# High parts of the transferred columns made by VectorE, three-pass splitting widened, tower weights loaded last

### Which function is being tuned?

```python
row, col = np.triu_indices(num_fields, k=1)
inner = x[:, row] * x[:, col]
fm = jax.nn.relu(jnp.einsum('bpd,ad->bpa', inner, attn_W) + attn_b)
scores = jnp.einsum('ba,bpa->bp', gnn_feature, fm)
attn = jax.nn.softmax(scores, axis=1)
attn_output = jnp.einsum('bp,bpd->bd', attn, inner) * 100.0
z = jnp.concatenate([gnn_feature, attn_output], axis=1)
h = jnp.concatenate([z, r_gnn_feature], axis=1)
h = jnp.maximum(h @ W_top1 + b_top1, 0.0)
h = jnp.maximum(h @ W_top2 + b_top2, 0.0)
y = h @ W_top3
```

### What does the change do?

In three sets of a block, chunk 0 stays plain, ScalarE makes `high` of chunks 1 to 3, VectorE makes `low` of the same three, and chunks 4 and 5 have `high` from VectorE and `low` by the DMAs. In the fourth set no chunk is plain: ScalarE and VectorE serve chunks 0 to 2, and chunks 3 to 5 have `high` from VectorE and `low` by the DMAs. GpSimd's add no longer waits for ScalarE's `high`. VectorE makes its `high` of odd sets ahead of the `low` of the set before. The tower's weights go into freed slots of `emb` and `fields` and are loaded after the last set's copy; their sums are VectorE's first work after the loop. GpSimd's gather now stands ahead of its `gnn_col` copy. Cut to its core:

```diff
-    PLAIN = CHUNK
-    SPLIT = 2 * HALF - PLAIN
-    BY_ACT = SPLIT - CHUNK
+    SPLIT = 2 * HALF
...
+        w1_home = [(BLOCKS - FINAL_LAG - 3 + k) % EMB_RING for k in range(3)]
+        w2_home = (BLOCKS - FINAL_LAG - 2) % FIELD_RING
...
+        def plain_chunks(s):
+            return 6 if s < WHOLE else (0 if s % BSETS == BSETS - 1 else 1)
+
         def by_dve(s):
-            return SPLIT - 2 * CHUNK + (CHUNK // 2 if s % TSETS >= 2 * BSETS else 0)
+            first = CHUNK * plain_chunks(s)
+            return slice(first, first + 3 * CHUNK)
+
+        def by_dma(s):
+            return slice(by_dve(s).stop, SPLIT)
...
-                sp.dma_start(low[:, s % SPLIT_RING, by_dve(s):SPLIT].bitcast(fp32),
-                             x[:, s % X_RING, PLAIN + by_dve(s):2 * HALF]).then_inc(end_copied[s % SPLIT_RING], 16)
+                sp.dma_start(low[:, s % SPLIT_RING, by_dma(s)].bitcast(fp32),
+                             x[:, s % X_RING, by_dma(s)]).then_inc(end_copied[s % SPLIT_RING], 16)
...
-                if T < 0 and 0 <= s - FIRST_LOAD < TOWER_PARTS:
-                    load_tower(s - FIRST_LOAD)
...
+            for to, source in ((w3, w_top3), (b1, b_top1), (b2, b_top2)):
+                sp.dma_start(to[:, :], source).then_inc(tower_loaded, 16)
+            for k in range(3):
+                sp.wait_ge(final_filled, BLOCKS - FINAL_LAG - 3 + k + 1)
+                sp.dma_start(w1[k], w_top1[P * k:P * (k + 1), :]).then_inc(tower_loaded, 16)
+            sp.wait_ge(final_multiplied, BLOCKS - FINAL_LAG)
+            sp.dma_start(w2, w_top2.rearrange("(k p) n -> p k n", p=P)).then_inc(tower_loaded, 16)
...
                 pool.wait_ge(end_high_made, split(s))
-                pool.wait_ge(high_made, split(s))
-                nc.gpsimd.dma_start(out=low[:, s % SPLIT_RING, by_dve(s):SPLIT].bitcast(fp32),
-                                    in_=high[:, s % SPLIT_RING, by_dve(s):SPLIT].bitcast(fp32),
+                nc.gpsimd.dma_start(out=low[:, s % SPLIT_RING, by_dma(s)].bitcast(fp32),
+                                    in_=high[:, s % SPLIT_RING, by_dma(s)].bitcast(fp32),
...
-                nc.vector.tensor_scalar(high[:, s % SPLIT_RING, BY_ACT:SPLIT], x[:, s % X_RING, PLAIN + BY_ACT:2 * HALF],
+                nc.vector.tensor_scalar(high[:, s % SPLIT_RING, by_dma(s)], x[:, s % X_RING, by_dma(s)],
...
                 if e + 3 < SETS:
                     product(e + 3)
+                    end_high(e + 3)
                 if e + 2 < SETS:
                     remainder(e + 2)
                 if t == 0 and T >= 1:
                     softmax_scale(T - 1)
-                if e + 3 < SETS:
-                    end_high(e + 3)
...
-                if e == FIRST_LOAD + TOWER_PARTS + 4:
-                    dve.wait_ge(tower_loaded, 16 * TOWER_PARTS)
...
             T = TILES - 1
+            dve.wait_ge(tower_loaded, 16 * TOWER_PARTS)
+            nc.vector.tensor_tensor(w1[0], w1[0], w1[2], ALU.add).then_inc(w1_summed, 1)
+            nc.vector.tensor_scalar(w1[1], w1[1], 100.0, None, ALU.mult).then_inc(w1_summed, 1)
...
-                nc.scalar.activation(high[:, s % SPLIT_RING, 0:BY_ACT], x[:, s % X_RING, PLAIN:PLAIN + BY_ACT],
+                nc.scalar.activation(high[:, s % SPLIT_RING, by_dve(s)], x[:, s % X_RING, by_dve(s)],
...
-                whole = 3 if s < WHOLE else 1
+                whole = min(3, plain_chunks(s))
...
-                    for c in range(1, 3):
+                    for c in range(whole, 3):
...
-                    if c == 1:
+                    if CHUNK * (3 + c) == by_dma(s).start:
                         pe.wait_ge(end_made[s % SPLIT_RING], 16 * split_uses(s))
```

More of the change, by code:

```diff
@@ L56, in dlrm_tower_kernel @@
     DIAG_PARTS = TSETS // DIAG_PART
-    TOWER_PARTS, FIRST_LOAD = 10, 16
+    TOWER_PARTS = 7
     AHEAD = 9
@@ L91, in dlrm_tower_kernel @@
         attn_bias = sb("attn_bias", [P, 1])
-        w1 = sb("w1", [P, 3, HIDDEN1])
-        w2 = sb("w2", [P, HIDDEN1 // P, HIDDEN2])
         w3 = sb("w3", [P, HIDDEN2 // P])
@@ L100, in dlrm_tower_kernel @@
         last_result = sb("last_result", [1, P])
+        w1_home = [(BLOCKS - FINAL_LAG - 3 + k) % EMB_RING for k in range(3)]
+        w2_home = (BLOCKS - FINAL_LAG - 2) % FIELD_RING
+        w1 = [emb[:, place, :, :].rearrange("p m n -> p (m n)") for place in w1_home]
+        w2 = fields[:, w2_home:w2_home + 2, :, :].rearrange("p a b w -> p (a b w)")[
+            :, 0:HIDDEN1 // P * HIDDEN2].rearrange("p (k n) -> p k n", k=HIDDEN1 // P)
         x_flat = x[:, :, :].rearrange("p s n -> p (s n)")
@@ L269, in fill_diag @@
                                      diag_filled[part % 2], 16)
[L271 to L281, removed]
             for s in range(WHOLE, SETS):
@@ L355, in _ @@
                 end_remainder(s)
-                if (s + 2) % BSETS == 0 and s + 2 < SETS:
-                    set_columns((s + 2) // BSETS)
                 for ahead in (2 * s + 4, 2 * s + 5) if 2 * s + 5 <= s + AHEAD else (s + AHEAD,):
@@ L364, in _ @@
                         gather_set(ahead, gathered[n % EMB_SEMS])
+                if (s + 2) % BSETS == 0 and s + 2 < SETS:
+                    set_columns((s + 2) // BSETS)
                 if s % TSETS == 2 * BSETS and s // TSETS + 1 < TILES:
@@ L422, in remainder @@
                     dve.wait_ge(main_done, 2 * (s - SPLIT_RING) + 2)
-                nc.vector.tensor_tensor(low[:, s % SPLIT_RING, 0:by_dve(s)], x[:, s % X_RING, PLAIN:PLAIN + by_dve(s)],
-                                        high[:, s % SPLIT_RING, 0:by_dve(s)].bitcast(fp32), ALU.add).then_inc(
+                nc.vector.tensor_tensor(low[:, s % SPLIT_RING, by_dve(s)], x[:, s % X_RING, by_dve(s)],
+                                        high[:, s % SPLIT_RING, by_dve(s)].bitcast(fp32), ALU.add).then_inc(
                                             low_made, 1)
@@ L513, in _ @@
                     softmax_turn(T - 1, t // 2 - 1)
-                if e == FIRST_LOAD + TOWER_PARTS + 4:
-                    dve.wait_ge(tower_loaded, 16 * TOWER_PARTS)
-                    nc.vector.tensor_tensor(w1[:, 0, :], w1[:, 0, :], w1[:, 2, :], ALU.add).then_inc(w1_summed, 1)
-                    nc.vector.tensor_scalar(w1[:, 1, :], w1[:, 1, :], 100.0, None, ALU.mult).then_inc(w1_summed, 1)
             T = TILES - 1
+            dve.wait_ge(tower_loaded, 16 * TOWER_PARTS)
+            nc.vector.tensor_tensor(w1[0], w1[0], w1[2], ALU.add).then_inc(w1_summed, 1)
+            nc.vector.tensor_scalar(w1[1], w1[1], 100.0, None, ALU.mult).then_inc(w1_summed, 1)
             side_sums(BLOCKS)
@@ L649, in _ @@
                     normalize(T - 1, 3)
-                relu("A", e + 1)
                 if e == 0:
                     make_high(2)
+                relu("A", e + 1)
                 if t == 0 and T >= 1:
@@ L684, in passes @@
             def passes(s, c, to):
-                cols = slice(CHUNK * c - PLAIN, CHUNK * (c + 1) - PLAIN)
+                cols = slice(CHUNK * c, CHUNK * (c + 1))
                 h, l = high[:, s % SPLIT_RING, cols], low[:, s % SPLIT_RING, cols]
@@ L816, in tower @@
                 if layer == 0:
-                    terms = [(w1[:, 0, m * P:(m + 1) * P], gnn[:, cols]), (w1[:, 1, m * P:(m + 1) * P], attn_out[:, cols])]
+                    terms = [(w1[0][:, m * P:(m + 1) * P], gnn[:, cols]), (w1[1][:, m * P:(m + 1) * P], attn_out[:, cols])]
                 elif layer == 1:
```

### What did one profiled run look like?

How to read it: one execution, slowest core, us unless ns; L and a number is a source line. 1 busy time by engine, 2 the same in 40 slices (tenths; PEclk the granted TensorE clock), 3 DMA queues, 4 the chain that set the end, 5 groups by cost and what they waited for, 6 DMA issues and landing times.

```text
span 1208.1 us, 24664 instructions
## 1 busy us (share of the span) xinstructions
PE 1189.6 (98%) x9378; PEld 946.1 (78%) x9378; DVE 1122.0 (93%) x952; ACT 987.1 (82%) x1049; POOL 822.7 (68%) x654
## 2 busy tenths in 40 slices
PE   8999999999999999999999999999999999999999
PEld 6777777787788887887777887787877877788866
DVE  6899999999999999999999999999999999999953
ACT  5888898888888888788878889788888888888864
POOL 8877868676687675877668776877767677577300
PEclk9999999999999999999999999999999999999999
DMA  4667576565765667565666566665576565766520
GB/s 110 167 159 166 136 173 158 141 143 144 167 159 140 138 163 167 135 149 142 157 161 147 131 146 172 148 149 139 137 179 148 135 145 144 172 147 144 135 46 1
DMA packets 114350, 173.26 MB, mean 143 GB/s; under 512 B 43701, under 2 KB 44474, under 8 KB 114234
## 3 DMA queue, kind: packets, MB, share of 16 engines
q0 software_dynamic: 45024, 91.59, 40.0%
q1 hardware_dynamic: 69066, 80.11, 19.7%
q10 hardware_dynamic: 144, 0.00, 0.0%
HBM read 19.34 MB, written 0.00 MB: 16 GB/s over the span
## 4 chain that ended last, share of the span: by engine, by line
PE 74%; DMA 7%; issue 6%; POOL 5%; ACT 4%; DVE 3%; SPq 0%; DVEq 0%; POOLq 0%; ACTq 0%
PE main_psum L687 15%; PE scores_psum L739 15%; PE main_psum L689 13%; PE main_psum L688 13%; PE main_psum L697 10%; DMA low<-high 6%; PE main_psum L755 4%; POOL emb L304 3%; PE main_psum L836 2%; ACT high L565 2%; PE main_psum L769 2%; DVE x L409 2%; POOL low L335 1%; DMA low<-x 1%; ACT fm L557 1%
## 5 line engine op out<-in xcount | busy, mean ns | idle before, releaser
L557 ACT ACTIVATE fm<-main_psum,attn_bias 128x1056 f32<-128x1056 f32 x512 | 583.6, 1140 | 181.2 <-PE main_psum L689 178.9
L409 DVE TENSOR_TENSOR x<-fields 128x2112 f32<-128x2112 f32 (+1 forms) x257 | 601.2, 2340 | 2.2 <-ACT fields L581 1.9
L304 POOL DMA_INDIRECT emb<-table,index x256 | 516.8, 2019 | 67.9 <-issue 58.7
L687 PE MATMUL main_psum<-high,minus_w_high 128*128 128x352 f32 x1270 | 495.1, 390 | 12.7 <-DMA low<-high 8.9
L335 POOL DMA_DIRECT2D low<-high x254 | 238.8, 940 | 265.3 <-ACT high L565 205.6
L689 PE MATMUL main_psum<-low,attn_w_high 128*128 128x352 f32 x1270 | 412.3, 325 | 0.0
L688 PE MATMUL main_psum<-high,minus_w_low 128*128 128x352 f32 x1270 | 411.7, 324 | 0.0
L423 DVE TENSOR_TENSOR low<-x,high 128x1232 fp32r<-128x1232 f32 (+1 forms) x254 | 354.0, 1394 | 30.8 <-ACT high L565 27.2
L565 ACT ACTIVATE high<-x 128x1408 fp32r<-128x1408 f32 x254 | 349.9, 1377 | 2.4 <-DVE x L409 2.4
L687 PEld LDWEIGHTS main_psum<-high,minus_w_high 128*128 128x128 f32 x1270 | 239.5, 189 | 105.8 <-issue 29.3
L688 PEld LDWEIGHTS main_psum<-high,minus_w_low 128*128 128x128 f32 x1270 | 239.6, 189 | 26.2
(11 more groups left out here) (69 smaller groups left out, 365.1 us busy)
## 6 DMA issues: line engine op xcount, KB each, us to landing
low<-x SPq DMA_DIRECT2D x192, 264.0 KB
low<-high POOLq DMA_DIRECT2D x192, 264.0 KB
low<-x SPq DMA_DIRECT2D x62, 352.0 KB
low<-high POOLq DMA_DIRECT2D x62, 352.0 KB
emb<-table,index POOLq DMA_INDIRECT x256, 2.6
diag<-normed_t SPq DMA_DIRECT2D x112, 33.0 KB
w<-w_top SPq DMA_DIRECT2D x3, 256.0 KB, 3.8
gnn<-gnn_t SPq DMA_DIRECT2D x1, 512.0 KB, 3.5
```

Source lines behind the costliest of these rows:

```text
L304: nc.gpsimd.indirect_dma_start(out=emb[:, n % EMB_RING, v, :], out_offset=None, in_=table, in_offset=bass.IndirectOffsetOnAxis(ap=index[:, ...
L409: nc.vector.tensor_tensor(to.rearrange("p (g k i) -> p g k i", g=rows, k=SHIFTS), left, right, ALU.mult).then_inc(product_ready, 1)
L557: nc.scalar.activation(fm[:, s % FM_RING, HALF * part:HALF * (part + 1)].rearrange("p (c n) -> p c n", c=3), main_psum[:, at:at + 3, 0:CHU ...
L687: nc.tensor.matmul(to, minus_w_high[:, :], h, start=True, stop=False)
```

### What were the times without the change?

| what | value |
|---|---|
| median of 3 runs | 1210.14 us (1206.3 to 1211.63) |
| profiled execution, its own time | 1209.88 us |
| its span in the trace | 1208.1 us |
| TensorE busy | 1189.6 us, 98% |
| VectorE busy | 1122.0 us, 93% |
| ScalarE busy | 987.1 us, 82% |
| GpSimd busy | 822.7 us, 68% |

### Faster or slower?

The kernel now needs 4.7% more time.

| what | before | after |
|---|---|---|
| median | 1210.56 us (4 runs) | 1265.87 us (4 runs, 1264.83 to 1266.65) |
| ratio | 1 | 1.0471, 95% interval 1.0457 to 1.0485 |
| span of the profiled execution | 1208.1 us | 1263.7 us |
| TensorE / VectorE busy | 98% / 93% | 95% / 91% |
| ScalarE / GpSimd busy | 82% / 68% | 72% / 59% |

A forecast was written before the change was run, and what follows sets the result against it. TensorE, busy 98% of the span, was taken to bound the loop, with VectorE at 93% close behind. The sum was 1210 - 6 - 14 + 8 + 1 = 1199 us, range 1178 to 1224 us.

The forecast's parts named there:

- TensorE saves 0.10 us in each of 63 sets, 6 us: On TensorE, the wholly split sets replace a plain chunk of 0.59 us by three passes of about 0.49 us: 6 us saved.
- 14 us of the waits for ScalarE's ReLU come back: On TensorE, ScalarE's high shrinks to 1,056 columns, so about 14 of 28.9 us waiting for a free bank return.
- The add loses the wait for ScalarE's high and starts earlier: On GpSimd, the add no longer waits for ScalarE's high and can start earlier; no separate size given.
- VectorE gets 20 us more, and that should just fit: On VectorE, high adds 56 us and low drops 36 us; net 20 us fits some 45 us idle in the loop.
- The transfers and their earlier start add 8 us: On the DMAs, 792 columns a set instead of 572 lengthen TensorE's waits, partly offset by the earlier start: 8 us added.
- The late load of the tower's weights adds 1 us: After the loop, loading the weights late was to add about 1 us.
- The way to slower: VectorE and DMAs no longer run ahead; TensorE waits 40 us over 254 sets, about 1230 us; chance of slower 0.23.

### Why was the prediction wrong?

The kernel took 1265.9 us where 1199 us had been forecast, with a range up to 1224 us. Main cause: the copy and the add that follow one another for each set grew from 572 to 792 columns on average, and to 1,056 in every fourth set, and in the fourth sets the add no longer ends in time for TensorE's part B within rings of three sets: 46 of the 48 us for which TensorE stands idle right before the pass that needs the add lie there. With nothing but these transfers cut to their former widths (the columns left out keep old values), the kernel took 1226.9 us instead of 1265.9 us; against the kernel before, run beside each, the ratio fell from 1.0471 to 1.0162, 37 of the 57 us. The rest is VectorE's wider `high`: with that cut to its former 352 columns as well it took 1207.5 us, 0.9986 of the kernel before. With `high` alone cut, 7 us came back (1257.6 us), so the shares of the two depend on the order in which they are taken away, and only their sum is fixed.

- **"TensorE saves 0.10 us in each of 63 sets, 6 us": not contradicted, and worth little.** The trace has 64 such sets, and a plain chunk still takes 0.59 us and a pass 0.16 us where the clock is full. With the transfers and VectorE's `high` both cut to their former widths the kernel was at 0.9986 of before, 1.7 us faster, so most of even these 6 us isn't seen.
- **"14 us of the waits for ScalarE's ReLU come back": wrong in sign.** ScalarE's busy time did fall, from 987.1 to 914.9 us, and TensorE's waits for the ReLU rose from 28.9 to 66.3 us. They follow from other stalls: the ReLU can't begin before TensorE has finished, and ScalarE itself waited 293.0 us for TensorE, against 178.9 us before. With the transfers cut and ScalarE's work left alone they were 31.8 us, and with VectorE's `high` cut too 31.5 us. So even where nothing else was lost, the shorter work of ScalarE brought back none of the 28.9 us.
- **"The add loses the wait for ScalarE's high and starts earlier": the wait only changed its name.** GpSimd waited 205.6 us for ScalarE before; it now waits 290.5 us for the copy, where before it was 28.5 us. The transfer that had stood just behind ScalarE became the last to end. Where the transfers and VectorE's `high` had their former widths this wait was 282.0 us, and the kernel lost nothing, so it isn't itself the loss.
- **"VectorE gets 20 us more, and that should just fit": the sum was right, the conclusion wrong.** `high` took 54.9 us more (56 forecast) and `low` 36 us less (36 forecast). The slope behind the 56 us didn't come out of the rows named for it: 381 ns at 352 columns and 419 ns at 512 give 0.24 ns a column and not 0.5; the medians of 344 ns at 352 and 528 ns at 704 columns give 0.52, so the right sum was in part luck. But 45 us of idle time on an in-order engine is not 45 us that can be filled: with the transfers already short, taking the added `high` away gave 0.0176 of the time, 21 us. The Trainium skill, VectorE: DVE Perf Modes, "The perf-mode tier table", has an fp32 `tensor_scalar` from SBUF at twice the rate of a `tensor_tensor`. The trace agrees: `high` grew from a median of 344 to 528 ns for 352 more columns, 0.52 ns each, and `low` has means of 1,254 and 1,439 ns at 1,056 and 1,232 columns, 1.05 ns each.
- **"The transfers and their earlier start add 8 us": this is the step that failed.** The transfers cost 37 us where 8 us had been put. The forecast judged the DMAs by their share of time, 60% to 82%, measured as 74%: they were not full on average. What counts is the length of one round: one fourth set in the chain has a copy of 4.09 us, an add of 5.87 us and 1.5 us for part B, 11.5 us, and the round of three sets that ends with a fourth set took 11.3 us before the change, against 13.4 us on average over all sets. The kernel before had the sign of it: of the 16.0 us of waits for the add, about half came with its wider transfers, as had been said, but all of them lay in every second set, and 10.5 us in the fourth sets, the ones that were then given the widest transfers and the earliest need. The cost doesn't follow the bytes either: with only the fourth sets' transfers cut to the others' width, 39% of the added bytes, 28 us came back (1238.4 us), of the 37 us that all the added width cost. Undoing the wholly split set altogether gave back 41 of the 57 us (1222.4 us).
- **A term that was missing: the clock.** After some of the stalls, one of 2.30 us for example, TensorE's passes ran at 1.2 GHz for a while (one every 0.29 us instead of 0.16 us); after another of 2.25 us they did not. The mean over the span went from 1.000 to 0.992, at most 10 us by estimate, which are a part of the 57 us. With the transfers cut it was 0.997, with VectorE's `high` cut as well 0.999.
- **"The late load of the tower's weights adds 1 us": about right, and nothing of it shows.** VectorE waited 6.8 us for it, in a stretch in which it had waited 5.4 us for TensorE before, and from the start of the loop's last pass to the end it took 44.0 us against 44.1 us.
- **The way to slower was named, with too small a size.** It was VectorE and the DMAs no longer running ahead, at 0.16 us a set and 1230 us. The 57 us lost and the 20 us that were to be saved are 77 us over 254 sets, 0.30 us a set, and the waits for the add were not spread over the sets but sat in every fourth.

The Trainium skill, DMA: Bandwidth & Descriptors, "Anatomy of one DMA", fits a transfer issued from GpSimd as 2.0 us and its bytes over 436 GB/s. By it, as an estimate, an add of 264 KB takes 2.6 us and one of 528 KB 3.2 us; the traces have 3.5 us for the first and 5.2 us for the second, so here the measurement decides. The same page, "Issuing engines are not separate DMA queues", has DMAs of all issuing engines share the same 16 engines and interleave. No run here separates how much of an add's length is that sharing.

What stays open: how the 14 us of the wholly split set that aren't the length of its transfers divide between VectorE's longer `high` and part B's earlier need; why ScalarE's shorter work and the 6 us of TensorE's gave almost nothing even with both costs cut away; and whether a fourth slot in the rings would have absorbed the longer round, which wasn't tried.

### What carries over to other kernels?

When work is handed to a chain of DMAs, price the chain by its latency inside the ring it must fit, copy, add and consumer in sequence, and not by the DMA engines' mean share of time. Set it against the shortest round and not the average one, here 11.3 us against 13.4 us: the place that already waits is where more length costs most. When a wait is removed, look for the one that had ended just before it, as it is what the engine will wait for next; but a long wait of an engine that doesn't set the pace is no loss, as the 282.0 us of GpSimd show. Two costs on one chain don't simply add: here the smaller, VectorE's, was worth 7 us while the transfers were long and 21 us once they were short.

### What did the runs show of the hardware?

- An accumulating DMA from SBUF to SBUF grew with its size, from issue to landing, in this loop and beside its other DMAs: medians of 3.5 us at 264 KB and 4.2 us at 352 KB in one kernel, 4.5 us at 352 KB and 5.2 us at 528 KB in another. The plain copies beside it showed no steady growth: 3.8 and 3.1 us at 352 and 528 KB in the second of these kernels, 3.1 and 3.5 us in the changed kernel.
- An idle stretch of TensorE of 2.30 us, in a loop where it is otherwise busy for 95% of the time, was followed by passes at 1.2 GHz, eight of them 0.29 us apart, before 2.4 GHz came back. After one of 2.25 us the granted clock stayed at 1.00.
- With the DMAs moving 183 instead of 143 GB/s, the instructions of ScalarE and VectorE kept their length: 1,141 against 1,140 ns for the ReLU, 2,342 against 2,340 ns for the product.
